# First cross-attention of a decoder layer: another order, repeated products, and the last output tiles in two banks

### What does this kernel compute?

```python
x = x + attn(layernorm(x), wq, wk, wv, wo, q_scale, k_scale)   # 16 heads of 128, rms-normed q and k
x = x + xattn(layernorm(x), ctx_512, Wq, Wkv_expand, Wout)     # 16 heads of 32
x = x + ffn(layernorm(x), Wg, Wu, Wd, Wr, Ag, Bg, Au, Bu, Ad, Bd)

# xattn
kv = latent_kv @ Wkv_expand.T
k, v = jnp.split(kv, 2, axis=-1)
scores = jnp.einsum('bhqd,bhkd->bhqk', qh, kh) * inv_sqrt_d
scores = jnp.where(causal, scores, jnp.finfo(scores.dtype).min)
out = jnp.einsum('bhqk,bhkd->bhqd', jax.nn.softmax(scores, axis=-1), vh)
return out.transpose(0, 2, 1, 3).reshape(b, sq, H) @ Wout.T

# ffn
h = jax.nn.silu(gate_base + g_lora) * (up_base + u_lora)       # for each expert
d_delta = h @ Ad_e.T @ Bd_e.T * SCALING
return base_out + acc                                          # base_out = silu(gate) * up @ Wd.T
```

### Which lines change?

- The context's high and low parts are made one step earlier (`B_CONTEXT`), on ScalarE before that step's exponentials; the high parts of the first two row tiles also come before the exponentials of their step.
- The weight piece split at step 126 is split beside the first cross-attention instead, where there are then four pieces.
- In groups without another group's output beside them, VectorE instead of ScalarE copies the turned probabilities 0 and 3 of each sequence but the last, and its low weight parts come after the reciprocals.
- `repeat(n)` puts n products of 128x128 by 128x512, whose result nobody reads, into bank 7, at seven places of the first cross-attention: twelve a round in the loop, and 6, 8 and 6 behind it.
- Behind the loop VectorE makes the low parts of two row tiles before the residuals of the late tiles.
- In the last group each output tile has a bank of its own (0 and 1); the products of ten of the eleven chunks of the first tile come before the last down factors, those of the second tile behind them, and the last chunk and the expert factors at the end. Each tile is stored as soon as it is summed.

```diff
--- before.py
+++ after.py
@@ -370,9 +370,10 @@
             return 16 * (w // 3 + 1)
 
 
-        B_SPLIT = [98, 100, 102, 104, 106, 108, 110, 112, 114, 116, 118, 120, 124, 126]
+        B_SPLIT = [98, 100, 102, 104, 106, 108, 110, 112, 114, 116, 118, 120, 124]
         B_ROWS, B_STATS, B_NORM = 111, 120, 122
         B_KEYS, B_TURN, B_VALUES, B_QUERIES = STEPS - 2, STEPS - 1, STEPS, STEPS + 1
+        B_CONTEXT = STEPS - 3
 
         def slot_b(n):
 
@@ -657,9 +658,10 @@
                     load_rows(yn, ahead, nxt, "yn_in")
                     sp.wait_ge(c["lnT"], (g + 1) * 2 * NT + tiles_of(nxt)[0])
                     load_rows(yn, ahead, nxt, "y")
-                sp.wait_ge(c["add"], g * NT + nt)
-                b0 = g * GB
-                sp.dma_start(rows_of(out, b0 * S, nb), y[0:tm, 0:nt, :]).then_inc(c["out"], 16)
+                for t in (range(1, nt + 1) if not nxt else (nt,)):
+                    sp.wait_ge(c["add"], g * NT + t)
+                    a = 0 if nxt else t - 1
+                    sp.dma_start(rows_of(out, g * GS, nb)[:, a:t, :], y[0:tm, a:t, :]).then_inc(c["out"], 16)
 
             for n in range(B_IN_A, len(B_PIECES)):
                 load_piece_b(n)
@@ -668,7 +670,7 @@
             for w in range(ALL - 3, ALL):
                 sp.wait_ge(s[f"st{w % 3}"], stored(w))
             over_groups(layer)
-            sp.wait_ge(c["out"], 16 * (FULL + (REST > 0)))
+            sp.wait_ge(c["out"], 16 * (FULL + tiles_of(REST)[0]))
 
         @block.gpsimd
         def _(pool):
@@ -897,9 +899,11 @@
 
             def begin_cross(n):
 
+                if n == B_CONTEXT:
+                    act.wait_ge(s["qlo"], ALL)
+                    act.wait_ge(s[f"qkT{(ALL - 1) % 2}"], turned(ALL - 1))
+                    context_hi(0, GS)
                 if n == B_KEYS:
-                    act.wait_ge(s["qlo"], ALL)
-                    context_hi(0, GS)
                     for t in range(2):
                         row_hi(0, t, TM, t)
                 if n == B_TURN:
@@ -919,6 +923,8 @@
                     take_o_hi(n - 2)
                 for u in turned_tile(n):
                     rows_hi(u)
+                if n <= B_KEYS:
+                    begin_cross(n)
                 if 0 <= n + 1 < STEPS:
                     exponentials(n + 1)
                 for u in valued_at(n):
@@ -929,8 +935,6 @@
                     probs_hi(n + 1)
                 for k in pieces_split(n):
                     split_first_hi(k) if k < 2 else split_hi(k)
-                if n == B_KEYS:
-                    begin_cross(n)
                 for k in b_pieces_split(n):
                     split_b_hi(k)
                 for u in projected_at(n):
@@ -977,12 +981,12 @@
                     op.then_inc(c["exp"], 1)
 
                 for b in range(nb + 1):
-                    if b:
+                    if b and (last_nb or b == nb):
                         take_turned(b - 1, 0)
                     if b < nb:
                         exponentials(b, 0)
                         exponentials(b, 1)
-                    if b:
+                    if b and (last_nb or b == nb):
                         take_turned(b - 1, 3)
                     if b < nb:
                         exponentials(b, 2)
@@ -1248,9 +1252,6 @@
             def begin_cross(n):
 
                 if n == B_KEYS:
-                    context_lo(0, GS)
-                    for t in range(2):
-                        row_lo(0, t, TM, t)
                     for m in range(3):
                         take_ck(0, GS, m)
                 if n == B_TURN:
@@ -1265,6 +1266,11 @@
                     largest_scores(n + 1)
                 if 0 <= n - 2 < STEPS:
                     take_o_lo(n - 2)
+                if n == B_CONTEXT:
+                    context_lo(0, GS)
+                if n == B_KEYS:
+                    for t in range(2):
+                        row_lo(0, t, TM, t)
                 for u in projected_at(n - 1):
                     sum_squares(u, 1)
                     mean_square(u)
@@ -1303,11 +1309,11 @@
                     begin_cross(n)
 
 
-            def add_out(g, t, tm):
+            def add_out(g, t, tm, bank=7):
                 if t == 0:
                     dve.wait_ge(c["moved"], g * 16 + 16)
                 dve.wait_ge(c["yp"], g * NT + t + 1)
-                dve.scalar_tensor_tensor(out=y[0:tm, t, :], in0=ps[0:tm, 7, :],
+                dve.scalar_tensor_tensor(out=y[0:tm, t, :], in0=ps[0:tm, bank, :],
                                          scalar=1 / (H_SCALE * W_SCALE), in1=y[0:tm, t, :],
                                          op0=ALU.mult, op1=ALU.add).then_inc(c["add"], 1)
 
@@ -1359,7 +1365,7 @@
                         dve.wait_ge(c["pv"], g * 4 * GB + 4 * b)
                     dve.tensor_copy(cpT[0:S, i, :, :],
                                     ps[0:S, 4 + i % 2, 0:HG * S].rearrange("p (h t) -> p h t", h=HG)
-                                    ).then_inc(c["pTd"], 1)
+                                    ).then_inc(c["pTe" if i in (0, 3) else "pTd"], 1)
 
                 def take_values(b):
                     dve.wait_ge(c["v"], g * GB + b + 1)
@@ -1389,14 +1395,18 @@
                     if b < nb:
                         for i in range(4):
                             largest_scores(b, i)
-                            if b and i >= 2:
+                            if b and i and not last_nb:
+                                take_turned(b - 1, i - 1)
+                            if b and i >= 2 and last_nb:
                                 take_turned(b - 1, i - 1)
                         for k in (range(V_ACT, nb) if last_nb and b == 0 else []):
                             take_values(k)
+                        for i in range(4):
+                            invert_sum(b, i)
+                            if b and i == 0 and not last_nb:
+                                take_turned(b - 1, 3)
                         for n in (beside_first(b - 1) if b and not last_nb else []):
                             split_b_lo(n)
-                        for i in range(4):
-                            invert_sum(b, i)
                     else:
                         dve.wait_ge(c["y"], g * 16 + 16)
                         take_turned(b - 1, 1)
@@ -1412,10 +1422,13 @@
                     norm(t)
                 for t in out_tiles_at(nb + 1, nb, last_nb):
                     add_out(g - 1, t, tiles_of(last_nb)[1])
+                ahead = 0 if last_nb else 2
+                for t in range(ahead):
+                    row_lo(g * 2 * NT + nt, t, tm, t)
                 for t in range(len(early), nt):
                     add_residual(t)
                 first = len(early) if not last_nb else min(2, len(early))
-                for t in range(first):
+                for t in range(ahead, first):
                     row_lo(g * 2 * NT + nt, t, tm, t)
                 for t in range(len(early), nt):
                     norm(t)
@@ -1537,7 +1550,7 @@
                 else:
                     sum_down(g, gs)
                     for t in range(nt):
-                        add_out(g, t, tm)
+                        add_out(g, t, tm, t)
 
             cross_attention(0, GB, 0)
             over_groups(layer)
@@ -1718,20 +1731,23 @@
                 for w in summed_at(n):
                     project_wo(w)
 
-            def project_out(g, piece, tm):
+            def project_out(g, piece, tm, bank=7):
 
                 t, j = divmod(piece, FC + 1)
                 a, b = t * tm, (t + 1) * tm
-                if piece == 0:
+                if bank != 7:
+                    if j == FC:
+                        pe.wait_ge(c["dlo"], g + 1)
+                elif piece == 0:
                     pe.wait_ge(c["dlo"], g + 1)
                 elif j == 0:
                     pe.wait_ge(c["add"], g * NT + t)
                 h_hi, h_lo, w_hi, w_lo = ((hb_hi[:, j, a:b], hb_lo[:, j, a:b], wd_hi[:, j, :],
                                            wd_lo[:, j, :]) if j < FC else
                                           (d_hi[:, a:b], d_lo[:, a:b], bd_hi[:, :], bd_lo[:, :]))
-                pe.matmul(ps[0:tm, 7, :], h_hi, w_hi, start=(j == 0), stop=False)
-                pe.matmul(ps[0:tm, 7, :], h_hi, w_lo, start=False, stop=False)
-                mm = pe.matmul(ps[0:tm, 7, :], h_lo, w_hi, start=False, stop=(j == FC))
+                pe.matmul(ps[0:tm, bank, :], h_hi, w_hi, start=(j == 0), stop=False)
+                pe.matmul(ps[0:tm, bank, :], h_hi, w_lo, start=False, stop=False)
+                mm = pe.matmul(ps[0:tm, bank, :], h_lo, w_hi, start=False, stop=(j == FC))
                 if j == FC:
                     mm.then_inc(c["yp"], 1)
 
@@ -1789,6 +1805,11 @@
                 pe.wait_ge(c["cke"], g * KC + KC)
                 pe.wait_ge(c["qpe"], g * KC + KC)
 
+                def repeat(n):
+
+                    for _ in range(0 if last_nb else n):
```

(25 more changed lines are left out.)

### What did one profiled run look like?

The page is one execution under the profiler, slowest core; times in us unless marked ns, Lnnn a source line. Parts: engine busy times, 40 slices in busy tenths (PEclk is TensorE's granted clock), DMA queues, the critical chain, the costliest instruction groups (busy, mean ns, idle before and its releaser), DMA issues.

```text
span 2560.1 us, 46046 instructions
## 1 busy us (share of the span) xinstructions
PE 2459.1 (96%) x16474; PEld 1334.5 (52%) x16474; DVE 1554.3 (61%) x3592; ACT 1340.1 (52%) x4109; POOL 844.0 (33%) x794
## 2 busy tenths in 40 slices
PE   6998999999999999999888999999999999999998
PEld 3554554554554555544454465465465465465466
DVE  7777766666566666666545655655655655655644
ACT  4554555555555555565464563563563563564433
POOL 3333333333333333333222422422422422422412
PEclk9999999999999999999969999999999999999999
DMA  5677667777677767798611001001001001001000
GB/s 157 147 175 164 148 151 166 157 166 167 144 164 169 156 154 179 163 187 186 145 63 50 33 18 53 1 18 53 1 18 53 1 17 53 1 18 41 8 17 14
DMA packets 456259, 241.56 MB, mean 94 GB/s; under 512 B 389136, under 2 KB 391824, under 8 KB 455284
## 3 DMA queue, kind: packets, MB, share of 16 engines
q1 hardware_dynamic: 456034, 238.63, 39.8%
HBM read 78.66 MB, written 32.77 MB: 44 GB/s over the span
## 4 chain that ended last, share of the span: by engine, by line
PE 90%; DVE 4%; ACT 3%; issue 2%; POOL 1%; POOLq 0%; ACTq 0%; DVEq 0%
PE ps L1553 25%; PE ps L1555 24%; PE ps L1554 24%; PE ps L1732 3%; PE ps L1733 2%; PE ps L1734 2%; PE ps L1846 2%; ACT mem L974 2%; PE ps L1830 1%; PE ps L1802 1%; PE ps L1742 1%; PE ps L1746 1%; PE ps L1744 1%; PE ps L1824 1%; DVE mem L1224 1%
## 5 line engine op out<-in xcount | busy, mean ns | idle before, releaser
L1553 PE MATMUL ps<-mem 128*128 128x512 f16 (+7 forms) x3992 | 1226.8, 326 | 46.0 <-issue 30.3
L1554 PE MATMUL ps<-mem 128*128 128x512 f16 (+7 forms) x3992 | 1238.2, 325 | 0.0
L1555 PE MATMUL ps<-mem 128*128 128x512 f16 (+7 forms) x3992 | 1222.2, 325 | 0.0
L1553 PEld LDWEIGHTS ps<-mem 128*128 128x128 f16 (+3 forms) x3992 | 413.5, 104 | 372.4 <-issue 51.2
L1555 PEld LDWEIGHTS ps<-mem 128*128 128x128 f16 (+3 forms) x3992 | 414.7, 104 | 316.7 <-issue 9.0
L1554 PEld LDWEIGHTS ps<-mem 128*128 128x128 f16 (+3 forms) x3992 | 416.4, 104 | 305.0 <-issue 8.0
L749 POOL TENSOR_TENSOR mem<-mem 128x500 f32<-128x500 f32 (+1 forms) x231 | 269.2, 1165 | 460.6 <-DVE mem L1505 194.6
L699 POOL TENSOR_TENSOR mem<-mem 128x8 f32<-128x8 f32 x100 | 163.7, 1637 | 510.1 <-DVE mem L1137 510.1
L844 ACT ACTIVATE mem<-ps,mem 100x100 f32<-100x100 f32 x512 | 169.1, 346 | 186.4 <-DVE mem L1167 185.4
L1505 DVE TENSOR_TENSOR mem<-mem 128x500 f16<-128x500 f32 (+1 forms) x231 | 144.7, 650 | 177.0 <-ACT mem L1032 170.8
L711 POOL TENSOR_TENSOR mem<-mem 100x400 f16<-100x400 f32 x128 | 158.5, 1238 | 184.6 <-ACT mem L854 184.6
(11 more groups left out here) (123 smaller groups left out, 3045.5 us busy)
## 6 DMA issues: line engine op xcount, KB each, us to landing
x<-mem SPq DMA_DIRECT2D x100, 256.0 KB, 2.9
mem<-x SPq DMA_DIRECT2D x75, 256.0 KB, 3.7
mem<-in_x SPq DMA_DIRECT2D x50, 256.0 KB, 3.3
mem<-x SPq DMA_DIRECT2D x12, 1000.0 KB
mem<-mem SPq DMA_DIRECT2D x32, 200.0 KB
mem<-mem SPq DMA_DIRECT2D x6, 1000.0 KB
out<-mem SPq DMA_DIRECT2D x6, 1000.0 KB
mem<-in_wq SPq DMA_DIRECT2D x16, 256.0 KB, 4.1
```

What stands on the lines that cost most here:

```text
L1553: pe.matmul(out_ap, ah, bh, start=(i == 0), stop=False)
L1554: pe.matmul(out_ap, ah, bl, start=False, stop=False)
L1555: mm = pe.matmul(out_ap, al, bh, start=False, stop=(i == len(pairs) - 1))
```

### How fast was the old version?

| | |
|---|---|
| median of 3 runs | 2565.74 us (2563.83 to 2566.78) |
| the profiled execution | 2562.61 us, span 2560.1 us |
| TensorE busy | 2459.1 us (96% of the span) |
| VectorE / ScalarE / GpSimd busy | 1554.3 / 1340.1 / 844.0 us |
| mean granted TensorE clock | 0.981 |
| the chain that ended last | TensorE 90%, VectorE 4%, ScalarE 3%, issue 2% |

### What did the forecast say?

The prediction saw gains at four places where TensorE waits or runs at its lower clock, with hardly any idle time before 1240 us. 4.5 + 6 + 2 + 6 = 18.5 us gave 2547.5 us, range 2539 to 2557.

### What happened to the run time?

Run time went down by 1.1%.

| | before | after |
|---|---|---|
| median | 2566.26 us | 2535.33 us (2533.46 to 2538.25) |
| ratio, 95% interval | | 0.9888 [0.9873, 0.9903] |
| profiled execution, span | 2560.1 us | 2531.7 us |
| mean granted TensorE clock | 0.981 | 0.994 |

The kernel is 1.1% faster by this ratio (1.2% by the two medians). Both traces can be cut at the same events: the 1.6 us "issue" wait of TensorE near the end of self-attention (at 1246.81 us in the kernel before, 1248.20 after), VectorE's first maxima of the cross-attention's sequence 1 and of sequence 5, the router's first reduction of group 1 and of group 7, and the end.

The account below looks back on a forecast made before the run.

Parts of the forecast that it names:

- the sum: All four places together: 4.5 us, 6 us, 2 us and 6 us gained, 18.5 us in total.
- Entry, forecast 4.5 us: Start of the first cross-attention: splitting the context one step earlier lets key products fill a 6.16 us wait; 4.5 us gained.
- the transposes of the last probabilities: At the start of the first cross-attention, these keep part of the 6.16 us wait, leaving 4.5 us gained.
- Loop, forecast 6 us: Softmax loop of the first cross-attention: a round falls from 9.2 to about 7.7 us; four rounds give 6 us.
- the repeats hold the clock: In the softmax loop, twelve repeated products of 0.22 us a round hold TensorE's clock up over most rounds.
- the fourth weight piece to ScalarE's gap: In the softmax loop, this piece fits into ScalarE's gap; no size of its own was given.
- Behind the loop, forecast 2 us: After the softmax loop: earlier rows and the better clock give 2 us, less what repeats stand in the way.
- End, forecast 6 us: Kernel's last output: 60 of 72 products no longer wait for the down factors; some 6 us gained.
- the idle term: At the kernel's end, about 3 us of TensorE idle time goes, TensorE stopping after 2533.40 and starting the output at 2536.34.
- The slow products: At the kernel's end, output products on half clock, 0.43 us each until 2540.4, cost 2.6 us that goes.
- TensorE's idle time before 1240 us: Up to 1240 us TensorE has hardly any idle time, and the change leaves that stage alone.
- The way to the other side: Softmax loop: clock stays at half despite repeats, four rounds cost some 16 us more, kernel about 2571 us; slower given 0.03.

### Why was the prediction wrong?

The prediction was 2547.5 us, with a range of 2539 to 2557; the kernel took 2535.33 us against 2566.26, ratio 0.9888 [0.9873, 0.9903]. The direction and the places were right; the terms for the entry, the stretch behind the loop and the end were too small, the term for the loop too large. Stages cut at the same events in both traces gained 29.8 us where the sum had 18.5.

**The main cause.** TensorE's waits at the entry of the first cross-attention and at the end of the kernel were filled with products that it had to do anyway: 8.0 and 9.0 us, 17.0 of 29.8. With the old entry put back that stage went from 38.1 to 46.4 us, and with the old end put back the last stage from 65.5 to 74.4. The edit of the entry is three in one (the context's split, the order of the first row tiles, the place of a weight piece), which were not run apart. The second cause is TensorE's clock, held up by the repeated products: the changed kernel without them took 2542.62 us, ratio 0.9918, about 7.7 us more by the ratios, and the mean granted clock fell from 0.95 to 0.64 in the loop and from 1.00 to 0.78 behind it.

**Entry, forecast 4.5 us, measured 8.0.** TensorE waited there 6.16 us for the context, which was split late; the change splits it earlier. The step that failed was that the transposes of the last probabilities would keep part of the wait. They keep nothing: between 1253 and 1262 us TensorE is now busy 8.90 us of 9, with the same work drawn together. The 6.16 us wait went whole. Behind it the kernel before ran at clock 0.50 to 0.69 until 1265 us, and its 259 products took 38.2 us where the same ones now take 36.2: 6.0 us of idle time and 2.0 of slow products are 8.0 us. The prediction's 4.5 us had to cover both.

**Loop, forecast 6 us, measured 4.1.** That the repeats hold the clock was right: on the kernel before, repeats alone took the loop from clock 0.57 to 0.95 and from 35.8 to 33.2 us. The round (one sequence's work) was sized wrong: the forecast took four rounds from 9.2 to 7.7 us. Before, the first took only 8.2 us, which makes 1.0 us of the miss of 1.9. After, they took 7.3, 8.1, 8.1 and 8.2 us. The term put at nothing was VectorE's weight part: the forecast gave the fourth weight piece to ScalarE's gap, and said nothing of the low parts, which the change moves behind the reciprocals. There they end the round: the first maximum (0.6 us), sixteen exponentials (5.1), the last reciprocal (0.1 until the weight part starts), the weight part (1.6) and the output's low part (0.5) make up the 8.1 us with only 0.2 between them. In a round at full clock in which the weight parts took 2.32 us instead of 1.59 (the old entry put back), the round took 8.8 us instead of 8.2. The chain through TensorE is as long: it holds 2.2 us of repeats and the score products, which take 0.9 to 1.0 us at full clock and not the 0.8 that was forecast. Neither the repeats in that chain nor the weight parts were thinned out in a run, so what either costs by itself is not shown. With the two copies back on ScalarE and the weight parts ahead of the reciprocals the last two rounds, at full clock, took 8.5 and 8.6 us.

**Behind the loop, forecast 2 us, measured 7.1.** This is the largest miss. The step that failed was the size: 2 us for earlier rows and a better clock, without a row of the trace for this stretch. It stood at a mean clock of 0.78 over 39.1 us, with waits between; after the change the clock is 1.00 over 32.1 us. The parts do not add up: repeats alone gain 2.0 us here (clock 0.91), everything but the repeats 1.4 (clock 0.78), all together 7.1. Of the order, the row parts moved ahead are 1.2 us: without them 33.3 us, still at clock 1.00. Which of the other edits the repeats need here to keep the clock at 1.00 was not run apart; with the copies moved back it stayed at 1.00 (32.9 us), with the old entry it did not (0.90, 34.8 us).

**End, forecast 6 us, measured 9.0.** The mechanism was right, the idle term mis-sized. The waits for the last down factors, the expert factors and the first tile's sum were 2.6, 1.9 and 0.9 us, 5.4 in all; the prediction had counted 3 us of idle time and 0.7 for the sum. It took all of 2533.40 to 2536.34 us for idle, where TensorE still worked on the last down factors until 2534.41, and it left out the wait of 2.6 us ahead of them. The slow products were sized about right, 2.6 us against 2.9: the same 566 products of the stage take 58.7 us instead of 61.7. The last sum begins 0.7 us nearer to the end, with one tile to store behind it instead of two. 5.4, 2.9 and 0.7 are the 9.0 us.

**Not forecast: 1.6 us between the first and the last router.** The kernel before has a stretch behind router 2 with the clock at 0.83 over 10 us, in code that is the same in both kernels; after the change it is 1.00 there. Among the experiments, in the same code, the stage lost nothing, 1.6 us once or 1.6 us twice, so it is not the change's own work in any way that was shown. The prediction also called TensorE's idle time before 1240 us hardly any; it is 52.6 us in the kernel before, more than all that was gained, and the change leaves it.

**The way to the other side.** It had the clock stay at half in spite of the repeats, and TensorE's added work then cost 16 us. The loop with repeats never showed that: its mean clock was 0.90 to 0.95 in every kernel that had them.

The Trainium skill ("TensorE: Matmul & The Clock Gate", section "What's actually happening") says that the slow clock is the default and activity lifts it. The traces agree: the clock fell to 0.50 behind the 6.16 us wait at the entry, and in the loop it stood at 0.64 without and 0.95 with the repeats. One place does not fit: around router 2 it fell while the rows show TensorE busy 4.00 of 4.00 us.

### What carries over to other kernels?

Read the granted clock of every stretch around a change, not only of the one that it aims at: a stretch of moderate waits can stand on half clock, and then gains twice, by the waits and by the products. Where TensorE must wait, give it first products that are due anyway (a bank of its own for each of the last two tiles and another order of their products was all that it needed here, and it was worth 9 us); products that nobody reads are worth placing only where nothing else is due, and look whether they stand in the chain between dependent work (2.2 us of a round did here). Work of another engine that is moved behind its last dependent step belongs into the sum of the round too. When a wait is to be filled, count all products that could move into it before granting that part of it will stay.

### What did the runs show of the hardware?

- The clock fell with short waits too. In the loop without the repeats, TensorE's longest wait was 2.1 us, and the mean granted clock was 0.64.
- It also fell around router 2, about 1.7 us of lost time, where the rows show TensorE busy 4.00 of 4.00 us (0.83 and 0.75 in two neighbouring stretches of the kernel with the old entry). In the kernel before, the 2.7 us ahead of such a fall, 1554.28 to 1557.03 us, hold the router's 48 products of 128x125 by 128x8. The same products run in the traces that have no fall there, so what brings it on in one run and not in another stays open.
- The first 1243 to 1254 us, of the same code in eight kernels, differ by 11.6 us from trace to trace. That is more than most of the single effects here, and only stages cut at common events tell them apart.
